# Batch 0's first stacks picked by TensorE, the end in two halves of the rows, the last batch but one finished by VectorE inside the last batch

## The chip, the core and the metric

The kernel runs on one core of a Trainium2 chip. A core has five engines that run their own instruction queues and meet at semaphores: TensorE (PE, matrix products into the eight banks of PSUM), VectorE (DVE), ScalarE (ACT), GpSimd (POOL) and SyncE (SP, which here issues most of the DMAs). The metric is the device time of one execution in microseconds. The kernel before takes 405.53 us, the median of 3 runs (405.22 to 406.51).

## The reference

Input x is 8 batches of 512 tokens of 128 channels, float32. One transformer layer is computed, with the normalization behind each sum:

```
q, k, v = x @ wq.T + bq, x @ wk.T + bk, x @ wv.T + bv     # 16 heads of 8
q, k    = rope(q), rope(k)                                # pairs (2i, 2i+1) rotated by the token's angle
att     = softmax(causal(q @ k.T / sqrt(8)))              # per head, 512 x 512
x       = layernorm(x + (att @ v) @ wp.T + bp)
xd, wd  = mx_fp6(x), mx_fp6(weight)                       # blocks of 32: amax/7.5 as scale, nearest E2M3 value, times scale
out     = layernorm(x + xd @ wd.T + bias)
```

## The kernel before

**Heads and stacks.** Queries and keys are projected in float32, rotated, and split into three bf16 parts (high, middle, low) whose sum is the float32 value. A score product then contracts over a stack of six pairs of parts times 8 channels, 48 rows, for a head, and two heads share the 128 partitions (rows 0 to 47 and 64 to 111). qs holds eight such pairs of heads, ks the same with zeros in the other head's rows (ks[:, s]). To get from part (row = channel and head) to the stack, each part is written to DRAM (`write_parts`, L346, three DMAs with copies) and read back in the stack's order (`stack`, `stack_pairs`, L373). For batch 0 pairs 0 and 1 are read first (`first_stacked`), then the other six. Two more rows in qs hold the negated row maximum in two bf16 parts (`send_max_rows`, L327, from `maxrow`), against rows of ones in ks (`stack_ones`).

**The loop.** Each batch has four groups of four heads, each group ten banks (slots k = 0 to 9). A slot does one `score_unit` (L533, with the causal mask added by L536) for the group two ahead, whose row maxima VectorE takes (L842) and splits (L862, L866), and one `softmax_bank` (L554), which ScalarE exponentiates into `prob` (L718) and GpSimd masks (L1077, in odd slots). In slots 0, 2 and 6 come the value products of the group before (L574), in float32, four heads side by side. Three banks serve the maxima, two the exponentials, one the values and two everything else ("misc"): projections of batch b+2, values' projection of b+1, transposes, the output projection, and the quantized linear layer. Where each of these stands is written out by hand: MISC for TensorE, ACT_AT, DVE_AT and POOL_AT for the others, as (group, slot). Each engine runs its queue strictly in that order.

**The back of a batch** runs one or two batches later: `norm_y` (division by the softmax's sum), transpose, output projection, first residual and normalization (statistics and moments on VectorE, `deviation` as a power on GpSimd, `shift` on VectorE, `norm` on ScalarE), quantization (`block_scales`, `binades` on VectorE, `over_scales`, `step_down`, `round_add`, `round_sub`, `dequantize` on GpSimd, `half_ulp` on ScalarE), transpose, linear layer, second residual and normalization, store.

**Ahead of the loop.** SP and ScalarE issue the loads. TensorE waits for `first_in` (xT of batch 0, all four weights, identity and mask, bias columns). VectorE waits besides for `const_in`, three transfers: cosine and sine, bias rows, and fw, the weights to be quantized. VectorE rotates and splits batch 0's q and k, takes v, quantizes fw (`quantize_weights`, twelve steps) and does part of batch 1's rotation, GpSimd the rest of that. Then come the score units of groups 0 and 1 and their maxima, and the loop begins.

**Behind the loop.** The last group's values, then in one line over all 512 rows: transpose, `norm_y`, transpose, projection, normalization (two tiles on ScalarE, two on VectorE by `norm_rest`), quantization on VectorE, transpose, linear, second normalization, store. Batch 6's transposed xd, linear layer, second normalization and store stand there too, in between.

## Time and profile before

| | |
|---|---|
| median of 3 runs | 405.53 us |
| the profiled execution | 406.07 us |
| its span, first to last instruction | 404.3 us |
| PE busy | 343.8 us, 85% |
| DVE busy | 320.6 us, 79% |
| ACT busy | 274.5 us, 68% |
| POOL busy | 241.1 us, 60% |

Busy time is from the page's first part. A share is an average over the start, the loop and the end, which differ. The profile calls a product or an operation by its line number, "out<-in" gives the names, and "idle before <-releaser" says how long the engine had stood still and what ended that, as the semaphores show it. DMA-issuing instructions stand on SPq and ACTq with their issue time only.

### The profile page before, as it was taken

Reading aid. Unit: us, or ns where it says so; the run is one execution under the profiler, and the core shown is the slowest. Engines: PE = TensorE matmul, PEld = TensorE weight load, DVE = VectorE, ACT = ScalarE, POOL = GpSimd, SP = SyncE. Lnnn points to the kernel's source line nnn. Section 1 sums busy time; section 2 is a strip of 40 time slices with the busy share of each in tenths; the row PEclk is TensorE's granted clock in tenths of the full one; section 3 lists DMA queues with packets and bytes.
Section 4 is the critical chain, followed back from the end, with each engine's and each line's share of the span. In section 5 each row is a group of like instructions: output and inputs, shape, how many; then the busy total and the mean of one; then the engine's idle time right before and its main releaser. Section 6 shows DMA issues by size and latency. Waiting matters only on the chain.

```text
span 404.3 us, 8050 instructions
## 1 busy us (share of the span) xinstructions
PE 343.8 (85%) x2785; PEld 183.6 (45%) x2817; DVE 320.6 (79%) x833; ACT 274.5 (68%) x534; POOL 241.1 (60%) x314
## 2 busy tenths in 40 slices
PE   3506899999999999999999999999999999987512
PEld 1103555455345644555455644554456445532301
DVE  2949988878988899889889898889988998852472
ACT  3240588777876887688867887688767776778131
POOL 7057167436784768665884788477854374548421
PEclk9658999999999999999999999999999999999955
DMA  4296522281208420750357031833065000100000
GB/s 172 90 224 181 119 44 81 83 193 19 80 26 190 79 97 11 185 106 2 106 146 148 2 105 63 182 50 106 3 159 106 29 1 2 30 28 27 1 26 28
DMA packets 27109, 33.69 MB, mean 83 GB/s; under 512 B 3136, under 2 KB 24032, under 8 KB 25696
## 3 DMA queue, kind: packets, MB, share of 16 engines
q1 hardware_dynamic: 25420, 31.20, 30.7%
q10 hardware_dynamic: 1648, 1.97, 2.0%
q8 instruction: 23, 0.38, 0.4%
q14 instruction: 18, 0.15, 0.1%
HBM read 17.96 MB, written 14.68 MB: 81 GB/s over the span
## 4 chain that ended last, share of the span: by engine, by line
PE 55%; DVE 14%; POOL 11%; ACT 9%; issue 5%; DMA 3%; POOLq 0%; SPq 0%; ACTq 0%; DVEq 0%
PE val_ps L574 13%; PE max_ps L533 11%; PE exp_ps L554 10%; DVE rowmax L842 7%; PE misc L503 5%; PE misc L489 5%; PE max_ps L536 5%; ACT prob L718 4%; PE misc L496 3%; POOL prob L1077 2%; POOL xq L461 2%; ACT x L735 2%; DMA ks<-k_parts 2%; POOL rot_a L444 2%; POOL rot_b L439 2%
## 5 line engine op out<-in xcount | busy, mean ns | idle before, releaser
L842 DVE TENSOR_REDUCE rowmax<-max_ps 128x1 f32<-128x384 f32 (+2 forms) x448 | 213.5, 528 | 29.8 <-PE max_ps L536 27.4
L718 ACT ACTIVATE prob<-exp_ps 128x512 f32<-128x512 f32 x320 | 185.6, 595 | 66.2 <-PE exp_ps L554 63.6
L1077 POOL TENSOR_SCALAR_AFFINE_SELECT prob<-prob 128x512 f32<-128x512 f32 (+1 forms) x160 | 87.2, 547 | 118.4 <-ACT prob L718 118.0
L554 PE MATMUL exp_ps<-qs,ks 128*128 128x512 bf16 (+2 forms) x510 | 120.8, 300 | 8.1 <-ACT prob L718 6.2
L533 PE MATMUL max_ps<-ks,qs 128*128 128x384 bf16 (+3 forms) x482 | 112.5, 300 | 11.7 <-DMA ks<-k_parts 9.6
L574 PE MATMUL val_ps<-prob,val 128*32 128x512 f32 (+3 forms) x1024 | 88.4, 441 | 0.5 <-issue 0.5
L533 PEld LDWEIGHTS max_ps<-ks,qs 128*128 128x128 bf16 x512 | 44.1, 98 | 87.5 <-issue 51.4
L536 PE MATMUL max_ps<-causal_bf,ident_bf 128*128 128x256 bf16 (+1 forms) x320 | 80.9, 253 | 2.2 <-DVE rowmax L842 0.5
L554 PEld LDWEIGHTS exp_ps<-qs,ks 128*128 128x128 bf16 x512 | 46.0, 98 | 38.8 <-ACT prob L718 21.8
L735 ACT ACTIVATE x<-x,nmr,rstd 128x128 f32<-128x128 f32 x60 | 28.7, 487 | 19.8 <-DVE nmr L903 19.8
L536 PEld LDWEIGHTS max_ps<-causal_bf,ident_bf 128*128 128x128 bf16 x320 | 31.6, 99 | 11.6 <-issue 0.3
L574 PEld LDWEIGHTS val_ps<-prob,val 128*32 128x32 f32 x1024 | 22.3, 108 | 24.1 <-issue 20.6
L692 ACT ACTIVATE rot_b<-misc,bcol 64x512 f32<-64x512 f32 x32 | 21.9, 683 | 10.6 <-PE misc L496 5.0
L444 POOL TENSOR_TENSOR rot_a<-rot_a,rot_b 128x512 f32<-128x512 f32 x14 | 17.8, 1270 | 17.9 <-DVE rot_b L439 17.1
L496 PE MATMUL misc<-xT,wT 128*128 128x512 f32 x32 | 20.1, 722 | 8.7 <-DMA wT<-proj_wT 5.0
L489 PE MATMUL misc<-tab,y_raw 128*128 128x128 f32 x128 | 20.0, 279 | 1.3
L724 ACT ACTIVATE y_raw<-val_ps 128x512 f32<-128x512 f32 x32 | 18.9, 592 | 2.1 <-PE val_ps L574 2.1
L822 DVE SCALAR_TENSOR_TENSOR rot_a<-misc,bcol,tab 128x512 f32<-128x512 f32 x16 | 12.0, 747 | 9.2 <-ACT rot_b L692 9.0
L489 PE MATMUL misc<-tab,rnd 128*128 128x128 f32 x32 | 5.6, 303 | 15.1 <-DVE rnd L467 12.4
L873 DVE RECIPROCAL rden<-misc 128x16 f32<-128x16 f32 x32 | 8.0, 249 | 12.1 <-PE misc L489 12.1
L1091 POOL TENSOR_TENSOR rstd<-vpe,half 128x4 f32<-128x4 f32 x16 | 16.4, 1022 | 1.3
L489 PEld LDWEIGHTS misc<-tab,y_raw 128*128 128x128 f32 x128 | 14.3, 141 | 5.4 <-ACT y_raw L724 5.2
(84 smaller groups left out, 355.1 us busy)
## 6 DMA issues: line engine op xcount, KB each, us to landing
qs<-q_parts SPq DMA_DIRECT2D x14, 384.0 KB
ks<-k_parts SPq DMA_DIRECT2D x14, 384.0 KB, 6.2
q_parts<-part SPq DMA_DIRECT2D x8, 384.0 KB, 2.6
k_parts<-part SPq DMA_DIRECT2D x7, 384.0 KB, 2.6
xT<-xT SPq DMA_DIRECT2D x8, 256.0 KB, 3.2
q_parts<-part SPq DMA_DIRECT2D x8, 256.0 KB, 2.9
x_res<-x SPq DMA_DIRECT2D x8, 256.0 KB, 3.0
y<-x SPq DMA_DIRECT2D x8, 256.0 KB, 2.7
```

The source lines that it names most:

```text
L444: eng.tensor_tensor(rot_a[:, which, :], rot_a[:, which, :], rot_b[:, which, :], ALU.add)\
L489: last = nc.tensor.transpose(use.ps[:, i * P:(i + 1) * P], src(i), ident)
L496: nc.tensor.matmul(use.ps[:, :], wT[:, w, :], xT[par][:, :], start=True, stop=True)\
L533: nc.tensor.matmul(bank[:, at:at + width], qs[par][:, p, i * P:width], ks[par][:, s, p, 0:width], start=at == 0, stop=False, skip_group_ch ...
L536: nc.tensor.matmul(diagonal, ident_bf[:, :], mask, start=False, stop=True, skip_group_check=True).then_inc(max_full, 1)
L554: last = nc.tensor.matmul(exp_ps[k % 2][:, at:at + T - j * P], ks[par][:, s, p, j * P:(j + 1) * P], qs[par][:, p, j * P:T], start=True, st ...
L574: last = nc.tensor.matmul(val_ps[32 * c:32 * c + VW, j * P:T], val[par][:, j, 4 * g + c, :], pr, start=j == 0, stop=j == 2, skip_group_che ...
L692: last = nc.scalar.activation(rot_b[to:to + 64, which, :], use.ps[at:at + 64, :], ACT.Identity, bias=bcol[at:at + 64, which:which + 1])
L718: nc.scalar.activation(prob[g % 2][:, k, :], exp_ps[k % 2][:, :], ACT.Exp, scale=EXP_SCALE).then_inc(exp_done, 1)
L735: one = nc.scalar.activation(h[:, i, :], h[:, i, :], ACT.Identity, bias=nmr[:, which, i:i + 1], scale=rstd[:, which, i:i + 1])
L842: return V.tensor_reduce(to, scores, X, ALU.max)
L1077: G.affine_select(out=at, in_=at, compare_op=ALU.is_ge, fill=0.0, base=0, pattern=pattern, channel_multiplier=-1).then_inc(masked, 1)
```

## The change

At the start, batch 0's first four pairs (of eight) no longer go through DRAM. A 0/1 matrix for each of q and k, pair and part (24 of 128x128, bf16, 786 KB, loaded into prob[1]) lets TensorE pick and place the rows; three products, one for each part, sum up to a stack in PSUM, and ScalarE (and VectorE for two) copy it into qs and ks. Loads are put into another order, fw and bias rows no longer hold VectorE, zero products (`keep_busy`) run on TensorE ahead of the projections and between picks. v of batch 0 gets its bias by a product and is copied by ScalarE. Batch 1's rotation goes to ScalarE and GpSimd. The quantization of the weights goes into batch 0, the transpose of the result to batch 1. In the last batch, batch 6 is normalized, quantized and finished inside the loop, by VectorE for what ScalarE and GpSimd did. Behind the loop every step is made twice, for tiles 0, 1 and tiles 2, 3, with banks of its own. Cut to its core:

```diff
@@ tables
-N_FIRST, N_CONST = 4, 3
+N_FIRST, N_LATE = 3, 2
+PICKS = ((0, 0), (0, 1), (1, 0), (1, 1), (0, 2), (1, 2), (0, 3), (1, 3))
+PICK_PS = (exp_ps[0], exp_ps[1], val_ps, max_ps[2], exp_ps[0], val_ps, exp_ps[1], exp_ps[0])
+PLACED_BEFORE = ((2, 1), (4, 2), (7, 2), (10, 2))
+MISC: ((3, 1), "xd_last"), ((3, 4), "linear_last")           # last batch only
+ACT_AT: "xd_last": (3, 2), "half_ulp_last": (2, 3), "weights": (0, 2)
+DVE_AT: "quantize_last": [(2, 1), (2, 3)], "norm_last": (3, 7), "weights": [(1, 4), (2, 6), (3, 2)]
+POOL_AT: "bias2_last": (3, 1), "bias1_last": (3, 7), "deviation_last": (3, 6)
@@ SP
 sp.dma_start(xT[0][:, :], xT_in[0]).then_inc(first_in, 16)
-sp.dma_start(wT[:, :, :], proj_wT).then_inc(first_in, 16)
 sp.dma_start(tab[:, 0:2 * T], tables[:, 0:2 * T]).then_inc(const_in, 16)
-sp.dma_start(xT[1][:, :], xT_in[1]).then_inc(x_loaded, 16)
+sp.wait_ge(first_in, 16 * N_FIRST)
+sp.dma_start(pick, picks).then_inc(pick_in, 16)
 stack_ones(sp, 0)
 write_parts(sp, 0, 0)
+write_parts(sp, 0, 1)                     # was on ACT's queue
 stack(sp, 0, 0, 0)                        # pairs 4 to 7 alone
+stack(sp, 0, 0, 1)                        # was on ACT's queue
+send_max_rows(sp, 0, 0, BEFORE["max"], 0)
+stack_ones(sp, 1)
 load_x(sp, 2, 0, BEFORE["v"])
 write_parts(sp, 1, 0)
 write_parts(sp, 1, 1)
-send_max_rows(sp, 0, 0, BEFORE["max"], 0)
-stack_ones(sp, 1)
+send_max_rows(sp, 0, 1, misc_use(0, "max", 0), 0)
+stack(sp, 1, 1, 0)
+stack(sp, 1, 1, 1)
...
@@ PE, start
+def pick_part(i, r):
+    which, p = PICKS[i]
+    pe.wait_ge((hi_done, mid_done, lo_done)[r], 1 + which)
+    one = nc.tensor.matmul(PICK_PS[i][:, :], pick_bf[:, which, p, r, :], part[:, which, r, :],
+                           start=r == 0, stop=r == 2, skip_group_check=True)
+    if r == 2: one.then_inc(picked, 1)
+pe.wait_ge(rowmax_cleared, 1)
+keep_busy(7)                              # 128x512 products of zeros
 pe.wait_ge(first_in, 16 * N_FIRST)
 project_front(0, BEFORE["q0"], WQ, 0)
 project_front(0, BEFORE["k0"], WK, 0)
-token_rows(BEFORE["v"], xT[0], wT[:, WV, :])
 project_front(1, BEFORE["q1"], WQ, 1)
-project_front(1, BEFORE["k1"], WK, 1)
+pe.wait_ge(pick_in, 16)
+for r in range(3):
+    for i in range(4):
+        pick_part(i, r)
+        if r == 0 and i == 1: keep_busy(4)
 for u in range(SLOTS):
     score_unit(0, 0, u, 0)                # units 0, 2 of groups 0, 1 wait for PLACED_BEFORE
+    # after u = 2: pick 4; 3: pick 5; 5: project k1; 6: pick 6; 7: pick 7
 for u in range(SLOTS):
     score_unit(0, 1, u, 0)
+    # after u = 2: turn_max(0, 0); 4 to 7: a quarter of first_values each
@@ ACT, start
-act.wait_ge(parts_out[which], PARTS_OUT[which] * f)      # in swap
+act.wait_ge(lo_done, 2 * f - 1 + which)                  # in swap
+act.wait_ge(parts_out[which], PARTS_OUT[which] * f)      # in split_hi
+loads in order: wT[0:2], bcol, identity and mask, xT[1], wT[2:4], brow, fw
+place_stack(0), (2, 0), (1), (3, 0); take_projection(1, q1); place_stack(4), (5, 0), (5, 1)
+take_projection(1, k1); place_stack(6), (7, 0), (7, 1); split_hi(1, 0); max_rows(0, 0)
+split_hi(1, 1); first_values; split_mid(1, 0); split_mid(1, 1)
@@ DVE, start
-dve.wait_ge(const_in, 16 * N_CONST)
+dve.wait_ge(const_in, 16)
 ... rotation and splits of batch 0 as before
-set_values(0, BEFORE["v"], 0)
-quantize_weights()
-rotate_cos(1, ...), rotate_sin(dve, 1, ...)              # q1 and k1
+place_key(2, 1)
+place_key(3, 1)
@@ POOL, start: after mid_done 2: memsets of val, qs[1]; cosine, sine, sum of q1 and k1
@@ last batch, DVE
+if (g, k) == DVE_AT["shift1"]: norm_all(b - 1, 0, x1, nmr1_done, x1_done)
+(2, 1): block_scales, over_scales   (2, 3): step_down, binades, round_add, round_sub, dequantize
+linear_last: add_residual, row_stats, moments   (3, 7): shift, norm_all
@@ last batch, PE, slot (3, 7)
+half_value_part(0, 0)
+half_value_part(1, 0)
@@ behind the loop, PE
+half_value_part(0, 1); half_value_part(1, 1); half_turn_y(0); half_value_part(1, 3); half_value_part(1, 2)
+half_turn_back(0); half_turn_y(1); half_project(0); half_turn_back(1); half_project(1)
+keep_busy(22)
+for h in range(2): half_turn_xd(h); half_multiply(h)
@@ behind the loop, DVE
+half_norm_y(0), (1); half_add(0), row_stats(0), moments(0); half_add(1)
+half_shift_row(0), half_norm(0); row_stats(1), moments(1); half_block_scales(0); half_shift_row(1)
+half_over_scales(0), half_step_down(0), half_binades(0); half_block_scales(1), half_over_scales(1)
+half_round(0); half_step_down(1), half_binades(1), half_round(1)
+half_add(0), row_stats(0), moments(0); half_add(1), row_stats(1), moments(1)
+half_shift_row(0), half_norm(0); half_shift_row(1), half_norm(1)
@@ behind the loop, POOL
+half_deviation(0, 0), (1, 0); half_bias(0), (1); half_deviation(0, 1), (1, 1)
@@ SP: the last batch is stored in two halves
```

## Rows read from the trace of the kernel before

**Rows 1.** Windows: start and length, busy us of each engine, clock, DMA share, GB/s.
```profile
0.00:29.70 29.70, 9.04 (x17) 3.18 (x18) 15.57 (x29) 11.13 (x16) 12.05 (x18) 0.71 0.57 162
44.00:88.00 44.00, 43.62 (x359) 22.90 (x362) 36.89 (x87) 34.95 (x67) 21.66 (x31) 1.00 0.38 93
2.50:5.00 2.50, 0.00 (x0) 0.00 (x0) 0.84 (x2) 1.28 (x1) 2.50 (x6) 1.00 0.98 321
```

**Rows 2.** Chain that ended last, start of the span: start us, us, what.
```profile
17.55 3.95 DMA q_parts<-part
...
23.23 6.33 DMA ks<-k_parts
```

**Rows 3.** Timeline of the start: start us, us, instruction, idle before and releaser.
```profile
2.21 0.45 ACTq L743 DMA_DIRECT2D fw<-ffn_w  x1
...
5.01 3.78 PE L496 MATMUL misc<-xT,wT 128*128 128x512 f32 x4 [5.01 <-DMA wT<-proj_wT]
...
7.12 1.38 ACT L692 ACTIVATE rot_b<-misc,bcol 64x512 f32<-64x512 f32 x2 [3.15 <-PE misc L496]
...
10.36 0.75 DVE L822 SCALAR_TENSOR_TENSOR rot_a<-misc,bcol,tab 128x512 f32<-128x512 f32 x1 [7.02 <-ACT rot_b L692]
...
15.86 1.47 DVE L454 TENSOR_TENSOR part<-rot_b,part 128x512 bf16<-128x512 f32 x2
...
30.42 6.33 DVE L842 TENSOR_REDUCE rowmax<-max_ps 128x1 f32<-128x512 f32 x14 [4.03 <-PE max_ps L536]
```

**Rows 4.** DMA issues: out<-in, queue, count, KB each, median us to landing.
```profile
ks<-k_parts ACTq DMA_DIRECT2D x2, 288.0 KB, 9.0
...
fw<-ffn_w ACTq DMA_DIRECT2D x1, 64.0 KB, 7.9
```

**Rows 5.** Timeline where the loop begins.
```profile
37.95 6.33 DVE L842 TENSOR_REDUCE rowmax<-max_ps 128x1 f32<-128x512 f32 x14 [0.71 <-PE max_ps L536]
...
44.51 2.20 ACT L718 ACTIVATE prob<-exp_ps 128x512 f32<-128x512 f32 x4 [6.67 <-PE exp_ps L554]
```

**Rows 6.** Timeline of the last batch and the end.
```profile
363.86 0.63 ACT L729 ACTIVATE mag<-xq 128x512 f32<-128x512 f32 x1 [0.81 <-POOL xq L461]
...
372.88 1.82 POOL L1077 TENSOR_SCALAR_AFFINE_SELECT prob<-prob 128x512 f32<-128x512 f32 x3
...
373.55 2.36 PE L574 MATMUL val_ps<-prob,val 128*32 128x512 f32 x32
...
379.53 1.16 PE L503 MATMUL misc<-wT,backT 128*128 128x128 f32 x8 [0.69 <-ACT backT L682]
...
384.22 0.16 DVE L903 SCALAR_TENSOR_TENSOR nmr<-mv,rstd 128x4 f32<-128x4 f32 x1 [0.17 <-POOL rstd L1091]
...
385.42 1.26 POOL L1098 TENSOR_TENSOR x_bias<-x,brow 128x512 f32<-128x512 f32 x1
385.49 1.22 DVE L903 SCALAR_TENSOR_TENSOR nmr<-mv,rstd 128x4 f32<-128x4 f32 x1 [0.47 <-POOL rstd L1091]
...
392.31 0.69 DVE L467 TENSOR_TENSOR rnd<-rnd,mxs 128x512 f32<-128x512 f32 x1
...
394.86 2.07 PE L503 MATMUL misc<-fwT,backT 128*128 128x128 f32 x8 [0.69 <-ACT backT L682]
...
400.66 0.88 ACT L735 ACTIVATE x<-x,nmr,rstd 128x128 f32<-128x128 f32 x2 [5.85 <-DVE nmr L903]
```

**Rows 7.** Groups of instructions by form: shapes, count, busy us, mean ns, idle before.
```profile
L439 POOL TENSOR_TENSOR rot_b<-rot_b,tab 128x512 f32<-128x512 f32 x12 | 15.3, 1274 | 0.0
...
L449 POOL TENSOR_TENSOR rot_b<-rot_a,part 128x512 f32<-128x512 f32 x14 | 16.2, 1160 | 0.0
...
L682 ACT ACTIVATE backT<-misc 128x512 f32<-128x512 f32 x16 | 9.6, 598 | 7.6 <-PE misc L489 7.6
...
L876 DVE TENSOR_TENSOR y_tok<-misc,rden 128x128 f32<-128x128 f32 x32 | 9.3, 292 | 1.1
```

**Rows 8.** Window where the granted clock falls, columns as in rows 1.
```profile
384.30:384.60 0.30, 0.00 (x0) 0.00 (x0) 0.26 (x2) 0.18 (x1) 0.22 (x2) 0.57 0.00 0
```

More of the change, by code:

```diff
@@ L240, in build_layer @@
         FRONT = ["q", "k"]
+        LAST = ["xd_last", "linear_last"]
         BACK = ["y_back", "project", "xd", "linear"]
@@ L253, in misc_order @@
             for (g, k), what in MISC:
+                if what in LAST and not last:
+                    continue
                 if what in FRONT and not has_front(b) or last and (what in ("v", "xd") or what == "max" and g == NG - 1):
                     continue
[L256 removed]
+                if first and (what in BACK or what == "y" and g == 0):
                     continue
[L258 to L262 removed]
+                order.append(((g, k), "weights" if what == "linear" and is_at(b, 1) else what))
             return order
@@ L633, in body @@
                     for k in range(SLOTS):
+                        ahead = first and g == 0 and k < 2
+                        if ahead:
+                            softmax_bank(b, g, k, par)
                         if g < 2:
@@ new lines, in half_turn, with half_rows @@
+            def half_turn(h, bank, ready, count, src, full):
+                pe.wait_ge(ready, count)
+                for i in range(2):
+                    last = nc.tensor.transpose(bank[:, i * P:(i + 1) * P], src(2 * h + i), ident)
+                last.then_inc(full, 1)
+            def half_rows(h, bank, ready, weights, full):
+                pe.wait_ge(ready, h + 1)
+                for i in range(2):
+                    at = 2 * h + i
+                    last = nc.tensor.matmul(bank[:, i * P:(i + 1) * P], backT[:, at * P:(at + 1) * P], weights,
+                                            start=True, stop=True)
+                last.then_inc(full, 1)
@@ L678, in _ @@
+            pe.wait_ge(exp_done, NG * SLOTS * B)
+            half_turn_y(1)
+            half_project(0)
+            half_turn_back(1)
+            half_project(1)
+            keep_busy(22)
+            for h in range(2):
+                half_turn_xd(h)
+                half_multiply(h)
         @block.scalar
@@ new lines, in half_row_stats, with half_row_moments @@
+            def half_row_stats(h, which, x, added):
+                dve.wait_ge(added, h + 1)
+                for i in range(2 * h, 2 * h + 2):
+                    last = V.bn_stats(stats[:, which, i, :], x[:, i, :])
+                last.then_inc(half_stats[which], 1)
+            def half_row_moments(h, which):
+                dve.wait_ge(half_stats[which], h + 1)
+                for i in range(2 * h, 2 * h + 2):
+                    last = V.bn_aggr(mv[:, which, i, :], stats[:, which, i, :])
+                last.then_inc(half_moments[which], 1)
@@ L934, in quantize_weights, with half_norm @@
+            def half_norm(h, which, x, done):
+                i = 2 * h + 1
+                dve.wait_ge(half_shift[which], h + 1)
+                V.tensor_scalar(x[:, i, :], x[:, i, :], rstd[:, which, i:i + 1], nmr[:, which, i:i + 1], ALU.mult,
+                                ALU.add).then_inc(done, 1)
+            def quantize_weights(steps):
                 amx, scl, inv = fw_s[:, 0, :], fw_s[:, 1, :], fw_s[:, 2, :]
@@ L1011, in body @@
                             add_residual(b - 2, misc_use(b, "linear"), x2, x1_bias, x1b_done)
+                        if first and (g, k) in DVE_AT["weights"]:
+                            quantize_weights(DVE_AT["weights"].index((g, k)))
                         if not first:
```

577 lines of the change are left out of this document (441 added, 136 removed).

## The prediction

> **What bounds the kernel now.** I read the windows first, then the chain of waits, and the timeline around each place that the diff touches. The windows [rows 1] divide the span. From 44 to 88 us TensorE (PE) is busy 43.62 of 44 us and VectorE (DVE) 36.89, with 7.1 idle: the loop over batches is TensorE's. In the first 29.7 us TensorE is busy for 9.04 only. So there is time to win ahead of the loop and behind it, and inside it nothing but what TensorE drops.
>
> The chain ahead of the loop [rows 2] holds batch 0's parts going to DRAM (17.55, 3.95 us) and back as stacks (23.23, 6.33 us). The timeline [rows 3] gives the compute before them: the projections at 5.01, ScalarE (ACT) swapping q's halves 7.12 to 8.50, VectorE's rotation from 10.36, its last split ending at 17.33; after them, the first row maximum at 30.42. Ahead of 10.36 the view names ScalarE, which was done with q at 8.50; fw, issued at 2.21, lands 7.9 us later [rows 3, 4], at 10.1. VectorE waits for all three of `const_in`, so it was this load.
>
> Then both groups of row maxima run at VectorE's pace, the second 37.95 to 44.28, and the first exponential stands at 44.51 [rows 5]. Behind the loop the steps stand in one line [rows 6]: masks to 374.70, values to 375.91, projection to 380.69, the quantization to 393.00, the last product from 394.86, normalization to 401.54. 2.8 us of store and end follow, to the span's 404.3.
>
> **The start.** The weights ahead of `first_in` are 128 KB instead of 256, but `bcol` keeps its place behind 128 KB on ScalarE's queue; I take -0.3 us (0 to -1). The Trainium skill ("Trainium Kernel Development and Optimization", Key Constraints) says that all issuing queues run on the same 16 DMA engines and that spreading issues saves issue time only; by it this term would be 0.
>
> The rotation no longer waits for fw: it can start 0.15 after the swap, at 8.65 instead of 10.36; with the 0.3 that is -2.0 us. VectorE's 6.97 us of rotation and splits are unchanged, so the last split ends near 15.3. The seven added matmuls, from 1.6 us on, end near 4.7 where the data arrive, so they hold nothing up. If they bring the clock up within q's projection, up to 0.9 more comes off (two projections took 3.78 us, [rows 3]); I take 0.3: 15.0.
>
> In place of the DRAM path, 17.33 to 29.69, stand the last pick (0.4 to 0.5), then VectorE's two key copies of some 0.69 each before its first maximum, ScalarE's copies beside them at 0.60 [rows 7]. 15.0 + 0.5 + 1.4 is 16.9 to 17.0 against 30.42: -13.4 us. SP's new wait for `first_in` holds back the pick matrices, and behind them only ones and parts that come later anyway. These matrices (786 KB, behind 1.66 MB, at the 321 GB/s of the first loads [rows 1]) land near 10.2; their first use is q's high part at some 11, and the last pick leaves 3 us more.
>
> What is late next is ScalarE. From 16.2 it has places 1 and 3 (1.2), q1's swap and copy (1.38 + 0.6), places 4, 5, 5 (1.8), k1 (2.0), 6, 7, 7 (1.8): done at 25.0. VectorE wants group 1's third unit at 17.0 + 6.33 + 0.45 + 1.3 = 25.1 and gets it 0.4 later. Its gap between the groups, 1.2 us, shrinks to 0.45, so group 1 ends at about 30.6 against 44.28: -13.7. The other path to the first exponential: k1 taken 23.3, GpSimd's (POOL's) cosine, sine and sum at 1.27, split on ScalarE, two rests at 1.16 [rows 7], the middle split: 30.3, against 44.51, -14.2. Queued behind ScalarE's waits here is that exponential alone. GpSimd's memsets behind its wait for `mid_done` (val, qs) end by 18.6, before q1 comes. TensorE's 24 picks, 5.2 us at full clock, lie beside VectorE's 12.7.
>
> SP's queue in its new order: q's and k's parts issued by 17.3, landed 3.95 behind, the rest of the stacks issued by 22.0. Batch 0's k stacks of 288 KB took 9.0 us [rows 4]; 192 KB should take 6 to 7, landing at 28.5, and by the full 9.0 at 31.0. They are wanted at 30.3. Behind them stand the maxima of group 0 (landed 29.3, wanted 29.4), x of batch 2, and batch 1's parts, which wait for GpSimd's splits at 31 to 32, no earlier than before; group 1's maxima, queued behind these, land near 37.5, wanted at 39.2; batch 1's stacks near 45, wanted at 49. Covered, the first narrowly. I take **-13.6** for the start, -15 to -10.5.
>
> **The loop.** Quantizing the weights moves from an idle stretch into batch 0, in three pieces of 1.0 to 1.3 us (four steps each, the 128x128 ones at 0.29 [rows 7]), beside 7.1 us of VectorE's idle time; three banks let TensorE run two units ahead. I take +0.4 (0 to 3.3, all of it uncovered). `split_hi` now waits for the parts of the batch before; they were issued some 30 us earlier, so nothing.
>
> **The last batch.** Norms leave ScalarE (4 x 0.4), but the half-ulp, now in slot 3 instead of 6 where it ran at 363.86 [rows 6], waits for VectorE's four norms, scales and product until about 361.5, with the next exponential queued behind it; the copy for `xd_last` adds 0.6 and the value parts brought to slot 7 add 1.0 on TensorE. The exponentials end some 0.7 later than before. GpSimd loses 3.8 us of rounding and gets `deviation_last` ahead of mask 3: it waits for the second residual's moments, about 372.3, and takes 1.3. Masks 3 and 4 then end near 374.2 and 376.1 (before 374.70), the last with `bias1_last` ahead of it.
>
> **The end.** In the old frame of time: half 0's values at 374.9, half 1's at 376.5 (375.91 before). With copies of half size taken as 0.4 (between 0.60 and half of it), the projections end at 378.0 and 379.4, against 380.69. VectorE is then the line: per half scales 0.9, product 0.4, step 0.4, binades 0.6, rounding 1.25 (0.69 for each whole operation before, 0.29 at a quarter of the size [rows 6, 7]), and sums, moments and norms of 1.9: 9 us of work, and some 2.0 of waits for GpSimd's power (1.0 whatever its size) and ScalarE: 390.3.
>
> One loss comes on top. At 385.49 VectorE's 128x4 product took 1.22 us, just while GpSimd added the bias (385.42, 1.26); the same product at 384.22 took 0.16 [rows 6]. Both half biases now run amid VectorE's steps, the first against `half_shift_row(1)`, on the chain. I count 0.9: 391.2, against 393.00. The Trainium skill ("SBUF — State Buffer", Who interferes with whom) calls this an exclusive lock when both engines read from SBUF through their shared port; the two rows agree with it, and without a lock the end would be 0.9 earlier.
>
> From there one half remains: transpose 0.35, copy 0.4, product 0.55 (2.07 for both at the low clock before), sum 0.4, statistics 0.8, power 1.3, shift and norm 0.7: 395.8, against 401.54. **-5.7** us for last batch and end together, -8 to -2.5.
>
> The clock fell to half (0.57 in the window of 384.3, [rows 8]) 3.7 us after the last matmul at 380.69. The 22 added matmuls end near 384.2, the next work comes at 388.2: just at that edge. I take it as still up; if not, the second half costs 0.7 more.
>
> **The sum.** 406.07 for the profiled execution - 13.6 + 0.4 - 5.7 = 387.2. It stood 0.54 above the median of 405.53, so 386.6 by the median; span 385.4.
>
> **Rivals.**
> - *The stacks' second leg.* Pairs 4 to 7, or what stands behind them on SP, come later than wanted. For it: the row of 9.0 us; against: a third less data. It decides once k lands after 30.3; 2 to 4 us, 389 to 391. Chance 0.16.
> - *The halves don't pay.* Twice the instructions, of which the power costs 1.0 at any size, more locks, late masks: the end gains 2.5 to 3, 389.5. 0.14.
> - *The clock is low* at the start's picks or at the end: +0.7 to +2, 388. For it, how near the edge is. 0.10.
> - *Better than summed*: clock up at q, no cost in the loop, no stalls between halves: 384. 0.08.
> - *Slower.* One mechanism: `split_hi` on ScalarE waits for the parts' transfers ahead of the exponentials queued behind it. In six batches it would have to cost over 3.2 us each to eat the 18.9; the time would be 406 and more. Against: the 30 us above. 0.02.
> - *It doesn't do what it says*: the first maxima still wait, for the DRAM path by way of SP's order. Then only the fw wait goes, 398 with the end's gain. 0.01.
>
> The forecast has 0.49, with its own range 384.5 to 389. The range for all is 383.5 to 391. A difference under 0.3% can't be told from none here: faster 0.96, same 0.02, slower 0.02, since all cases but the slow one end far below 405.
>
> **What would show it.** The first row maximum at 17, the end of group 1 near 30.6, the first exponential beside it. A wait for k_parts on TensorE at 30 would make the stack rival right; more than 0.92 us per unit in batch 0, the quantizing uncovered. At the end, all in the new frame (13.2 less): last projection near 366.2, last rounding near 378.0, last norm near 382.6, a clock of 1.00 in the last transposes. A median above 391 would make a term of the start wrong, or something in the loop that I don't see.

## The result

The changed kernel takes 394.22 us (median of 4 runs, 393.26 to 394.36) against 405.78 for the kernel before beside it (4 runs, 405.22 to 406.51): a ratio of 0.971, interval 0.969 to 0.973. That is 11.6 us faster where the forecast had 18.9 and a range that ended at 391. The profiled execution took 394.14 us with a span of 392.4, 11.9 less than before.

**Where the time was won and where it went.** ScalarE copies each group's values out of PSUM (y_raw<-val_ps), once per group (in the changed kernel batch 7's last group comes in two halves instead); the start of that copy is a mark that both traces have. The distance between the two traces at a mark is the lead of the changed kernel there. The first exponential stands at 32.88 against 44.51 and the copies of batch 0 at 48.41, 58.57, 69.31 and 79.45 against 59.44, 69.31, 78.44 and 88.47:

| stretch | lead at its end, us | forecast |
|---|---|---|
| start, to the first exponential | 11.6 | 13.6 |
| batch 0, group 0 / 1 / 2 / 3 | 11.0 / 10.7 / 9.1 / 9.0 | 13.2 behind the batch |
| batches 1 to 6 and group 0 of batch 7 | 9.15 | 13.2 |
| batch 7, last two copies | 8.2, 7.7 | 12.5 |
| end of the span | 11.9 | 18.9 |

So the 7.0 us that are missing are 2.0 at the start, 2.1 in batch 0, 0.8 in the last batch and 2.1 behind it. Six whole batches changed nothing.

Windows of the changed kernel, the first two those of [rows 1], the others to be held against [rows 8] (start and length, busy us of each engine, clock, DMA share, GB/s):

```profile
0.00:29.70 29.70, 24.25 (x92) 10.09 (x94) 21.71 (x37) 17.11 (x28) 19.22 (x23) 1.00 0.52 165
44.00:88.00 44.00, 41.70 (x354) 22.68 (x357) 38.87 (x93) 32.98 (x63) 23.02 (x32) 1.00 0.46 104
353.60:354.00 0.40, 0.40 (x2) 0.07 (x2) 0.37 (x2) 0.40 (x2) 0.00 (x0) 0.50 0.00 0
380.00:382.00 2.00, 0.00 (x0) 0.00 (x0) 1.83 (x7) 0.42 (x1) 0.00 (x0) 0.68 0.00 0
382.00:384.00 2.00, 1.15 (x4) 0.75 (x5) 1.86 (x6) 0.38 (x1) 0.00 (x0) 0.50 0.00 0
```

TensorE is busy 24.25 us of the first 29.7 where it was 9.04 (5.08 of that are the eleven products of zeros). But from 44 to 88 it is busy 41.70 of 44 instead of 43.62: the loop, full before, has 1.9 us more of holes. And twice in the last batch and end the clock is at the lower of its two levels. The 1.00 in the first row says nothing of the first products: the two projections in it took 3.78 us, and 1.98 in kernels (bcol_first below is one) whose trace has the clock at full level from 5.0 us on.

Chain of waits of the changed kernel, start and batch 1's stacks (start us, us, what):

```profile
1.23 4.75 DMA bcol<-bias_cols
6.02 2.09 PE misc L562 x2
...
40.69 9.65 DMA ks<-k_parts
```

The 1 KB of bias columns lands at 5.98 and holds the first projection; of the DRAM path of [rows 2] nothing is left ahead of the maxima, and fw, 7.9 us under way in [rows 4], holds nobody. Timeline of the start, with the places of [rows 3, 5] (start us, us, instruction, idle before and releaser):

```profile
6.02 3.78 PE L562 MATMUL misc<-xT,wT 128*128 128x512 f32 x4 [1.60 <-DMA bcol<-bias_cols]
...
9.66 0.75 DVE L1086 SCALAR_TENSOR_TENSOR rot_a<-misc,bcol,tab 128x512 f32<-128x512 f32 x1 [4.18 <-ACT rot_b L892]
...
12.61 1.01 PE L709 MATMUL exp_ps<-part,prob 128*128 128x512 bf16 x2
13.42 1.91 PE L729 MATMUL max_ps<-rowmax 128*128 128x512 bf16 x4
...
17.52 0.69 DVE L1328 CAST ks<-val_ps 48x512 bf16<-48x512 f32 x1 [0.89 <-PE val_ps L709]
...
18.88 2.48 DVE L1106 TENSOR_REDUCE rowmax<-max_ps 128x1 f32<-128x512 f32 x4
...
25.02 1.29 DVE L1106 TENSOR_REDUCE rowmax<-max_ps 128x2 f32<-128x512 f32 x2 [0.22 <-PE max_ps L604]
...
26.70 6.32 DVE L1106 TENSOR_REDUCE rowmax<-max_ps 128x1 f32<-128x512 f32 x14
...
32.88 1.77 ACT L920 ACTIVATE prob<-exp_ps 128x512 f32<-128x512 f32 x3
```

The mechanism is the foreseen one: the rotation waits for ScalarE and no longer for fw, the DRAM path is gone from in front of the first maxima (18.88 against 30.42), and the gap between the two groups of maxima has shrunk from 1.2 to 0.4.

Timeline of batch 0 around the second piece of the quantization (the four steps from 57.21 to 59.91):

```profile
50.80 0.22 PE L604 MATMUL max_ps<-causal_bf,ident_bf 128*128 128x128 bf16 x1 [0.54 <-DMA ks<-k_parts]
...
57.71 1.09 DVE L1314 TENSOR_SCALAR x_bias<-x_bias 128x128 f32<-128x128 f32 x1
58.84 0.75 DVE L1315 SCALAR_TENSOR_TENSOR x_bias<-x_bias 128x128 f32<-128x128 f32 x1
...
57.57 1.15 POOL L515 TENSOR_TENSOR rot_b<-rot_a,part 128x512 f32<-128x512 f32 x1
58.81 0.64 POOL L1475 TENSOR_SCALAR_AFFINE_SELECT prob<-prob 128x512 f32<-128x512 f32 x1
...
61.07 0.22 PE L604 MATMUL max_ps<-causal_bf,ident_bf 128*128 128x128 bf16 x1 [1.19 <-POOL prob L1475]
```

TensorE stands twice, 0.54 us for batch 1's stacks (landed at 50.34) and 1.19 us behind VectorE, whose 128x128 operation L1314 took 1.09 us beside GpSimd's L515. (The view names GpSimd as the last releaser there; but the stand is gone in the kernel without the quantization, below, whose GpSimd does the same work.)

The last batch and the end of the changed kernel, with the places of [rows 6]; first ScalarE and TensorE around the half ulps, then VectorE and GpSimd at batch 6's normalization, then the second half:

```profile
352.38 0.63 ACT L931 ACTIVATE mag<-xq 128x512 f32<-128x512 f32 x1 [1.11 <-DVE xq L527]
...
353.55 0.61 PE L622 MATMUL exp_ps<-qs,ks 128*128 128x128 bf16 x2 [1.83 <-ACT prob L920]
354.08 1.51 PE L642 MATMUL val_ps<-prob,val 128*32 128x128 f32 x16
...
366.64 1.28 POOL L1484 TENSOR_TENSOR x_res<-x_res,brow 128x512 f32<-128x512 f32 x1
...
366.72 2.37 DVE L1174 TENSOR_SCALAR x<-x,rstd,nmr 128x128 f32<-128x128 f32 x4
...
373.29 4.70 PE L856 MATMUL max_ps<-qs,ident_bf 128*128 128x512 bf16 x21
...
376.45 0.72 POOL L1592 TENSOR_TENSOR x_bias<-x,brow 128x256 f32<-128x256 f32 x1
...
376.51 0.68 DVE L1236 SCALAR_TENSOR_TENSOR nmr<-mv,rstd 128x2 f32<-128x2 f32 x1 [0.35 <-POOL rstd L1584]
...
385.91 1.22 PE L832 MATMUL exp_ps<-fwT,backT 128*128 128x128 f32 x4 [0.47 <-ACT backT L1002]
...
389.67 0.49 ACT L1009 ACTIVATE x<-x,nmr,rstd 128x128 f32<-128x128 f32 x1 [0.70 <-DVE nmr L1236]
```

Three things to see. ScalarE stands 1.11 us for VectorE's xq with the next exponential queued behind, TensorE then stands 1.83, and the 16 value products after it take 1.51. Four normalizations of 128x128 take 2.37 us beside GpSimd's bias; the same four took 1.12 at 349.23. And a 128x2 product takes 0.68 beside a half bias (0.16 at 374.19, with GpSimd idle).

### The profile page after: what moved, and what is told of

It reads as the page before. It is cut to its first block, busy times and chain, and to the rows that moved or that the text cites. A ratio compares the mean times of both kernels' runs of the same rounds, so it can differ in the third digit from the quotient of the medians.

```text
span 392.4 us, 8276 instructions
## 1 busy us (share of the span) xinstructions
PE 358.0 (91%) x2864; PEld 190.8 (49%) x2898; DVE 330.9 (84%) x859; ACT 280.0 (71%) x544; POOL 240.3 (61%) x317
## 4 chain that ended last, share of the span: by engine, by line
PE 53%; DVE 16%; POOL 12%; ACT 8%; issue 5%; DMA 5%; SPq 1%; POOLq 0%; ACTq 0%; DVEq 0%
PE val_ps L642 12%; PE max_ps L601 10%; PE exp_ps L622 9%; DVE rowmax L1106 6%; PE misc L555 5%; PE misc L569 5%; PE max_ps L604 5%; PE misc L562 3%; ACT prob L920 3%; DMA ks<-k_parts 2%; POOL prob L1475 2%; POOL part L520 2%; POOL xq L527 2%; POOL rot_a L510 2%; POOL rot_b L505 2%
## 5 line engine op out<-in xcount | busy, mean ns | idle before, releaser
L642 PE MATMUL val_ps<-prob,val 128*32 128x512 f32 (+1 forms) x992 | 86.7, 445 | 0.5 <-issue 0.5
L937 ACT ACTIVATE x<-x,nmr,rstd 128x128 f32<-128x128 f32 x48 | 23.4, 488 | 6.9 <-DVE nmr L1167 6.9
L562 PE MATMUL misc<-xT,wT 128*128 128x512 f32 x32 | 19.1, 689 | 2.4 <-DMA bcol<-bias_cols 1.6
L505 POOL TENSOR_TENSOR rot_b<-rot_b,tab 128x512 f32<-128x512 f32 x14 | 17.8, 1270 | 0.0
L520 POOL TENSOR_TENSOR part<-rot_b,part 128x512 bf16<-128x512 f32 x14 | 16.2, 1158 | 1.1 <-ACT part L905 1.1
L515 POOL TENSOR_TENSOR rot_b<-rot_a,part 128x512 f32<-128x512 f32 x14 | 16.2, 1158 | 0.0
L1490 POOL TENSOR_TENSOR rstd<-vpe,half 128x4 f32<-128x4 f32 x14 | 14.3, 1021 | 1.1
```

Source lines behind the costliest of these rows:

```text
L505: eng.tensor_tensor(rot_b[:, which, :], rot_b[:, which, :], sin, ALU.mult).then_inc(sine_done, 1)
L520: eng.tensor_tensor(part[:, which, 2, :], rot_b[:, which, :], part[:, which, 1, :], ALU.subtract).then_inc(lo_done, 1)
L562: nc.tensor.matmul(use.ps[:, :], wT[:, w, :], xT[par][:, :], start=True, stop=True)\
L642: last = nc.tensor.matmul(val_ps[32 * c:32 * c + VW, j * P:T], val[par][:, j, 4 * g + c, :], pr, start=j == 0, stop=j == 2, skip_group_che ...
```

## The experiments

The kernel before had a median of 406.11 us beside the first four, 405.61 beside the next four, 405.41 and 405.25 beside the last six. Most medians of single edits differ by less than their intervals tell apart, so each is read by its own stretch of the trace, and the ratios are compared only where they are far apart.

| kernel | median (range), us | ratio to before (interval) |
|---|---|---|
| changed | 394.22 (393.26 to 394.36) | 0.971 (0.969 to 0.973) |
| end_undone | 397.02 (396.84 to 398.1) | 0.978 (0.975 to 0.980) |
| bcol_first | 393.22 (392.44 to 393.91) | 0.968 (0.965 to 0.970) |
| keep_start_11 | 393.5 (392.76 to 394.05) | 0.969 (0.966 to 0.971) |
| keep_end_38 | 393.93 (392.71 to 394.17) | 0.969 (0.966 to 0.971) |
| keep_end_0 | 393.83 (392.46 to 395.98) | 0.972 (0.968 to 0.976) |
| no_quant | 392.06 (391.89 to 393.48) | 0.968 (0.965 to 0.970) |
| quant_spread | 392.99 (392.27 to 393.54) | 0.969 (0.967 to 0.972) |
| stack_halves | 394.15 (392.81 to 394.46) | 0.973 (0.970 to 0.975) |
| half_ulp_4 | 392.76 (392.38 to 393.08) | 0.969 (0.968 to 0.971) |
| bias_early | 393.51 (392.65 to 393.94) | 0.971 (0.969 to 0.972) |
| picks_early | 394.52 (393.27 to 394.65) | 0.973 (0.971 to 0.975) |
| spread_halves | 391.95 (390.92 to 392.16) | 0.966 (0.964 to 0.968) |
| all_seven | 388.52 (387.93 to 389.41) | 0.959 (0.957 to 0.961) |
| all_nine | 387.67 (386.84 to 387.99) | 0.956 (0.954 to 0.958) |

**end_undone**: the changed start and loop, with the last batch and the end of the kernel before.

> The changed start and batch 0 with the old last batch and the old end. The marks of the two traces (ScalarE's copies of the values) say that the changed kernel is 11.0 us ahead of the old one at batch 0's first group, 9.0 from batch 1 on, 9.15 in batch 7's first, and 11.9 at the end. Theory A (start and end add up, each costs what its marks say): 9.1 us below the kernel before, 396.6, so the end brought 2.4 to 2.9. Theory B (the old end would have given the time back, because the early start meets the old order of the last batch): less than 8, 398 or more.

397.02 us, span 395.2 against 392.4. The new last batch and end are worth 2.8 us, half of the 5.7 in the forecast. The lead stays at 9.1 to the last copy here, so the 1.5 us that the changed kernel loses between group 0 and the last copy of batch 7 belong to the new last batch.

**bcol_first** and **keep_start_11**, the start:

```diff
-act.dma_start(wT[:, 0:2, :], ...)
 act.dma_start(bcol[:, :], bias_cols)
+act.dma_start(wT[:, 0:2, :], ...)
```
```diff
-keep_busy(7)
+keep_busy(11)
```

> The changed kernel with the bias columns issued ahead of the weights on ScalarE's queue. In the changed kernel bcol lands at 5.98, 4.75 us after its issue at 1.23, and releases TensorE's first projection at 6.02. Theory A (bcol waits for its place among the packets of 128 KB ahead of it): with it first, first_in is set by the weights or xT, near 4.9 to 5.2, first row maximum near 18.0 instead of 18.88, time 0.9 us less. Theory B (the loads as a whole set it: the same bytes share the same DMA engines, whatever the order): first_in at 5.8 to 6.0, no change beyond 0.2 us.

> The changed kernel with 11 instead of 7 zero products ahead of the projections, so that TensorE is busy from 1.25 us until the data arrive at 6.0 (7 end at 4.42, and TensorE then idles 1.6 us). Theory A (that gap keeps the clock at half: projections took 3.78 us for two, the picks 0.43 each): the clock is up at 6.0 or within q's projection, two projections take 1.9 to 2.6 us, the picks 0.22, first row maximum at 17.2 to 17.8 instead of 18.88, 1.1 to 1.7 us less. Theory B (zero products leave the clock low, whatever their number): the projections again 3.78 us, the time unchanged or 0.1 more, since 11 end near 6.0.

Timeline of bcol_first, TensorE and VectorE at the start:

```profile
5.90 1.98 PE L562 MATMUL misc<-xT,wT 128*128 128x512 f32 x4 [1.48 <-DMA wT<-proj_wT]
...
8.59 0.75 DVE L1086 SCALAR_TENSOR_TENSOR rot_a<-misc,bcol,tab 128x512 f32<-128x512 f32 x1 [3.11 <-ACT rot_b L892]
...
12.11 1.03 PE L709 MATMUL exp_ps<-part,prob 128*128 128x512 bf16 x2 [1.53 <-DMA prob<-picks]
```

With the bias columns first they land at 3.63 and the weights behind them at 5.86: whichever of the two stands second holds the first product, at 5.90 instead of 6.02. It was not the place of that one load (theory B). The projections ran at the full clock here (1.98 us instead of 3.78), and the rotation came 1.07 us earlier, but the first maximum only 0.37 (18.51), because the pick matrices, issued at 5.87 behind `first_in`, land at 12.06. In keep_start_11 the loads land later (products from 6.40), the projections take 1.98, and the first maximum is at 18.21; theory A held for the projections, not for the picks, over which the clock is at 0.50 again (from 11.32). With seven zero products and the same start the projections took 1.98, 2.56, 3.41, 3.65 or 3.78 us in other kernels, the first product came between 5.99 and 6.39, and the first maximum between 17.84 and 19.54. What these two runs moved lies inside that spread, but for the 0.1 us of the first product in bcol_first. The 1.98 came in all three kernels with eleven and in two of twelve with seven, which speaks for eleven and doesn't prove it.

Whatever the start won, about 0.3 us of it reached batch 0's third group: the first maximum was 0.37 and 0.67 us earlier, the copy of group 2 0.31 and 0.35 (69.0 in both, 69.31 in the changed kernel). In half_ulp_4, whose start is the unchanged one, 1.05 us at the first maximum left 0.25.

**picks_early**:

```diff
-sp.wait_ge(first_in, 16 * N_FIRST)
 sp.dma_start(pick, picks).then_inc(pick_in, 16)
```

> SP no longer waits for the first loads ahead of the pick matrices (786 KB), so these are on the rings at about 2.3 us. Theory A: all loads share the same engines, the bias columns and projection weights land up to 2.4 us later than 5.98 and the first row maximum comes 1 to 2.4 us later than 18.9; the time rises by 0 to 1 us, as part of a loss at the start is absorbed in batch 0. Theory B: each queue goes on by itself, the first projections stay at 6.0, the picks are there earlier than wanted, and the time is unchanged within 0.4 us.

The second half of the weights lands at 9.40 instead of 7.19, far outside what other runs of that order show (7.15 to 7.48), though it is on ScalarE's queue and the pick matrices are on SyncE's: the loads share, which is theory A's mechanism. What it costs isn't shown: the first product at 6.44 and the first maximum at 19.53 are what spread_halves has with the unchanged start (6.39, 19.54), and the median is 394.52. Nor was there anything to win, as the picks that landed at 10.98 in the changed kernel were early enough while the rotation was late.

**no_quant** (the quantization of the weights is left out, the plain weights are transposed), **quant_spread** and **stack_halves**, the loss in batch 0:

```diff
-"weights": [(1, 4), (2, 6), (3, 2)]            # four steps in each slot
+"weights": [(0, 5), (0, 7), (1, 1), ...]       # quant_spread: twelve slots, one step in each
```
```diff
+for half in range(2):                          # stack_halves: pairs 0 to 3, then 4 to 7
+    stack(sp, 1, 1, 0, half); stack(sp, 1, 1, 1, half)
+# score units of groups 0, 1 of batch 1 wait for the first half alone
```

> The changed kernel without the quantization of the weights: the twelve steps are left out and the plain weights are transposed instead. Theory A (in batch 0 two pieces meet GpSimd's operations: the piece at 57.2 takes 2.7 us for 1.1 of work, and TensorE waits 1.2 us behind it): batch 0's marks of the third group 1.0 to 1.3 us earlier, time 1.0 to 1.4 less. Theory B (VectorE's idle time covers the pieces, the 1.6 us lost in that group are all due to batch 1's stacks): 0.3 us or less.

> The changed kernel with the twelve steps one to a slot over batch 0 instead of three pieces of four. Theory A (a piece of 2.7 us is longer than the two units that three banks let TensorE run ahead, single steps of 0.3 to 1.1 are not): as without quantization within 0.3 us, so 0.8 to 1.3 less than the changed kernel. Theory B (VectorE's total is what counts): no gain, within 0.3.

> The changed kernel with batch 1's stacks read in two halves, pairs 0 to 3 first, and TensorE's first score unit of batch 1 waiting for these alone. In the changed kernel k's stack lands at 50.34 after 9.65 us, and TensorE waits 0.54 us at 50.8, with its load of weights waiting longer. Theory A (this wait is the stacks' and costs 0.5 to 1.0 us, and the lead of 11.0 us at the first group could not be kept beyond batch 1's arrival): third group's mark 0.5 to 1.0 earlier. Theory B (VectorE's quantizing delays that group anyway, so that an earlier stack shifts the wait to it): 0.2 or less, since the piece at 57.2 follows GpSimd's splits in time.

The time from the copy of group 0 to that of group 2 of batch 0 tells them apart; the kernel before needs 19.0 us for it:

| kernel | group 0 to 1 | group 1 to 2 | sum |
|---|---|---|---|
| before | 9.87 | 9.13 | 19.0 |
| changed | 10.16 | 10.74 | 20.9 |
| stack_halves | 9.99 | 10.75 | 20.7 |
| no_quant | 10.29 | 9.13 | 19.4 |
| quant_spread | 10.69 | 9.13 | 19.8 |
| spread_halves | 9.86 | 9.13 | 19.0 |
| all_seven | 9.86 | 9.13 | 19.0 |

Without the quantization the step from group 1 to 2 takes the 9.13 us of before: the three pieces cost 1.6 us there, where I had put 0.4 on all of them. (The median is 2.2 us less, but 1.1 of that is the clock in the last batch, see half_ulp_4.) In quant_spread the same operation runs where GpSimd has none beside it. Timeline of quant_spread, VectorE and TensorE:

```profile
48.40 0.22 DVE L1314 TENSOR_SCALAR x_bias<-x_bias 128x128 f32<-128x128 f32 x1
...
51.15 0.38 PE L601 MATMUL max_ps<-ks,qs 128*128 128x512 bf16 x1 [0.85 <-DMA ks<-k_parts]
```

It takes 0.22 us instead of 1.09, and group 2 is whole. What is left is TensorE's 0.85 us for batch 1's stacks (landed at 50.90). stack_halves alone keeps the loss of group 2, its third copy being 0.26 earlier than the changed kernel's: theory B's side, within the spread of the start.

**spread_halves**, both edits, asks whether these are two losses in a row.

> Two of the seven edits alone: the weights quantized one step per slot, and batch 1's stacks in two halves. Alone, the first kept the lead between groups 1 and 2 of batch 0 but lost 0.8 us ahead of group 1, the second left 1.7 us between groups 1 and 2. Theory A: these are two losses in a row, each showing only once the other is gone, and with both edits the lead stays at 11 us from group 0 to group 3: 1.9 us less than the changed kernel by its marks, about 392.2 by the median, or 391 if the last batch keeps its clock. Theory B: what the seven edits kept in batch 0 came from the clock at the start (its first maximum was earlier), and here the lead at group 2 is 9.5 to 10.2 as with the spreading alone, about 393.

The lead is 10.39, 10.40, 10.40, 10.29 at the four copies of batch 0: nothing is lost. Theory A, and the clock is out as an explanation, since the first maximum was late in this run (19.54). One thing explains why the single edits looked small: in the ten kernels that read batch 1's stacks whole and their picks late, the last of them landed between 49.98 and 51.04 us, and half_ulp_4, 1.05 us ahead at the first maximum, had it only 0.26 earlier. A TensorE that comes earlier waits longer (0.54 us in the changed kernel, 1.12 there), so this landing took most of what a start had won.

**half_ulp_4** and **bias_early**, the last batch:

```diff
-"half_ulp_last": (2, 3)
+"half_ulp_last": (2, 4)
```
```diff
-"bias1_last": (3, 7)
+"bias1_last": (3, 3)
```

> Only half_ulp_last moves, from slot (2, 3) to (2, 4), so one more exponential stands ahead of it on ScalarE. Theory A: in the changed kernel ScalarE stands 1.11 us for VectorE's xq with that exponential queued behind it, TensorE then stands 1.83 us, and in the profiled execution the granted clock fell to 0.50 behind this stand (16 value products of a turn 1.51 us instead of 0.86). Without the stand the lead over the kernel before stays at 9.0 us or more at groups 1 and 2 of the last batch (8.20 and 7.67 now) and the time falls by 0.7 to 1.3 us, to 393.2 or less. Theory B: VectorE is the line in the last batch and gets its half ulps 0.6 us later, so the clock stays up but the end moves by no more than 0.3 us.

> Only GpSimd's bias1_last moves, from slot (3, 7) to (3, 3). Theory A: its 1.28 us beside VectorE's last normalization of batch 6 (366.64) is what stretched that from 1.12 to 2.37 us on the chain; alone it takes 1.12 to 1.2 again and the time falls by 0.9 to 1.2 us, to about 393.1. Theory B: the masks and values of the second half are late anyway: at most 0.3 us.

Timeline of half_ulp_4, TensorE, to be set against the rows at 354.08 and 353.55 above, and of bias_early, VectorE:

```profile
351.88 0.86 PE L642 MATMUL val_ps<-prob,val 128*32 128x128 f32 x16
353.30 0.88 PE L622 MATMUL exp_ps<-qs,ks 128*128 128x128 bf16 x4 [0.56 <-ACT prob L920]
```
```profile
367.10 1.45 DVE L1174 TENSOR_SCALAR x<-x,rstd,nmr 128x128 f32<-128x128 f32 x4
```

From batch 7's group 0 to its last copy the kernels take one of three times: 16.75 us in all three that have the half ulps one slot later (the kernel before: 16.78); 17.17 or 17.18 in six that keep them in their place and whose value products ran at full clock behind the stand; 18.05 to 18.26 in the other five, in which the clock was at 0.50 for a while after it (the changed kernel's own trace among them). So the stand costs 0.4 us, and 0.9 to 1.1 more when the clock falls in it or just behind it, which it did in 5 profiled executions of 11. Theory A.

In bias_early the four normalizations take 1.45 us instead of 2.37, and from the last copy to the end of the span it is 26.8 us instead of 27.8: 0.9 won where it was looked for. Theory A by the trace; the median, 393.51, can't show it, since this run lost 0.6 us more of lead in batch 0 than the changed kernel, where its stacks landed at 50.93.

**keep_end_0** and **keep_end_38**, the zero products behind the projections (22 in the change):

> The changed kernel without the 22 products behind the last projection. Theory A (they end 4.4 us before TensorE is needed, too early to keep the clock up): the same time within 0.3 us, the transposes again 0.69 and products 1.22. Theory B (they do keep something up, or TensorE's single clock step was already shorter by them): 0.5 us or more longer.

> The changed kernel with 38 instead of 22 zero-work products behind the last projection. 22 end at 378.0, the granted clock is 0.50 from 381 on, the next transpose starts at 382.38. 38 would end near 381.5, ahead of it. Theory A (the low clock costs the end about 1.6 us: transposes 0.69 instead of 0.38 twice, products 1.22 instead of 0.71 twice, one behind the other on TensorE): last norm 1.6 us earlier, time 1.3 to 1.6 less. Theory B (VectorE's rounding sets the end, TensorE's part is hidden by it): 0.5 or less.

Timeline of keep_end_38, the second half's products:

```profile
383.43 0.71 PE L832 MATMUL max_ps<-fwT,backT 128*128 128x128 f32 x4 [0.47 <-ACT backT L1002]
...
385.80 1.22 PE L832 MATMUL exp_ps<-fwT,backT 128*128 128x128 f32 x4 [0.47 <-ACT backT L1002]
```

With none the end is as long as with 22 (27.8 us from the last copy in both): the 22 bring nothing, as the clock has fallen by the time the work comes either way. With 38 the first half ran at full clock, the last product did not, and 0.2 us came off (27.5): theory B. It is less than the lower clock had cost TensorE there, as VectorE rounds half 1 beside half 0's products.

**all_seven**: bcol_first, keep_start_11, keep_end_38, stack_halves, quant_spread, half_ulp_4 and bias_early together.

> Seven edits together: bias columns ahead of the weights, 11 instead of 7 products of zeros at the start, 38 instead of 22 at the end, batch 1's stacks in two halves, the quantization of the weights one step per slot, half_ulp_last in (2, 4), bias1_last in (3, 3). If the losses that I read stand in a row on TensorE's line and the chain (quantizing 1.0, half ulp 0.8, bias 1.0, start 0.3, clock at the end 0.3), 3.4 us less than the changed kernel: about 390.8. If they cover each other, 392 or more.

388.52 us, 5.7 less than the changed kernel, and 2.3 better than the sum that I had expected. By the spans it is 392.4 - 386.2 = 6.2: 1.15 at the first copy, 1.9 in batch 0, 0.0 in the six batches, 1.5 in the last and 1.65 behind it. 1.1 of the last batch's 1.5 is the clock that didn't fall. The start's gain passes at last, though its size is one that the unchanged start gives too (half_ulp_4's first copy was 1.07 us earlier). The last product runs at the full clock as well. That alone is 0.75 of the 1.65: up to the last rounding this kernel and bias_early are alike behind the last copy (19.1 us), and at the end they are 26.1 and 26.8. Timeline of all_seven, TensorE at the start and the end:

```profile
11.91 0.60 PE L716 MATMUL exp_ps<-part,prob 128*128 128x512 bf16 x2 [1.25 <-DMA prob<-picks]
...
380.17 0.71 PE L839 MATMUL exp_ps<-fwT,backT 128*128 128x128 f32 x4 [0.47 <-ACT backT L1009]
```

**all_nine**: two more.

```diff
 # GpSimd: behind the loop instead of in slot (3, 6), ahead of the last mask
+deviation(B - 2, 1, mv2_done, vpe2_done, rstd2_done)
 # VectorE: norm_all of batch 6 in (3, 7) gone; ScalarE, between its two halves' norms:
+norm(B - 2, 1, x2, range(NT), nmr2_done, x2_done)
```

> The seven edits, and two more in the last batch: GpSimd's power for batch 6's second normalization (1.22 us with its sum) behind the last mask instead of ahead of it, and those four normalizations on ScalarE between its two halves' norms, where it stands 2.3 us, instead of on VectorE ahead of batch 7's first half. Theory A: the last mask ends 1.2 us earlier, TensorE's stand of 0.63 us ahead of the values goes, and VectorE takes the first half at once: the line from the last mask to the projections is 1.0 to 1.3 us shorter, about 387.3 us. Theory B: the exponentials of the last slots, not the masks, set the values, or ScalarE's four norms push its first-half rounding back, and no more than 0.3 us is won: 388.2 or more.

Timeline of all_nine, GpSimd's last mask and VectorE's first operation on half 0:

```profile
363.39 0.64 POOL L1482 TENSOR_SCALAR_AFFINE_SELECT prob<-prob 128x512 f32<-128x512 f32 x1 [1.17 <-ACT prob L927]
```
```profile
364.20 0.21 DVE L1210 RECIPROCAL rden<-max_ps 128x8 f32<-128x8 f32 x1 [0.71 <-PE max_ps L831]
```

Window of all_nine over its first picks (columns as in the windows above):

```profile
12.30:15.60 3.30, 3.30 (x8) 1.11 (x9) 3.07 (x5) 1.86 (x3) 0.45 (x1) 0.50 0.00 0
```

VectorE now waits for TensorE at half 0, and the last mask for ScalarE's exponential. From the last copy to the end of the span it is 24.9 us instead of 26.1, the 1.0 to 1.3 of theory A. This run's first copy was 1.1 us later than all_seven's, with the picks at the low clock (the first two took 1.04 us, 0.60 in all_seven), so the spans are alike (386.3, 386.2); the median, 387.67, is 0.85 lower. This is the fastest kernel of the study, 17.6 us below the kernel before beside it.

## Why the prediction missed

The direction came out, and so did the mechanisms of the gain, the clock at q's projection excepted. The sizes did not: 18.9 us in the sum, 11.9 in the spans. The steps that failed are the sizes of all three terms. The start was put at -13.6 and measured -11.6 (later loads, low clock). The loop was put at +0.4 and measured +2.5 (the lock between VectorE and GpSimd, and batch 1's stacks, which had been called in time). Last batch and end were put at -5.7 and measured -2.8 (a fall of the clock, the batch 6 normalization beside GpSimd's bias, a late last mask).

- **First loads, -0.3: wrong sign, +1.0.** The first product is at 6.02, not 4.7, in spite of half the weights. I had priced the 128 KB that were removed and not the order: whichever of the first weights and the bias columns stands second on ScalarE's queue now lands at 5.9 to 6.0, where before the weights' whole 256 KB had landed at 4.96. The new order also issues the 512 KB of cosine and sine 0.45 us earlier (1.26 instead of 1.71); no run tells which load it was, so the cause is open. The Trainium skill's rule that I weighed ("Trainium Kernel Development and Optimization", Key Constraints), by which all queues share 16 engines, agrees with picks_early, where 786 KB on SyncE's queue held weights on ScalarE's back by 2.2 us. The 0 that I took from it for this term missed as well.
- **Rotation released by ScalarE: right**, and 1.3 us later than forecast for that one reason. Fw is gone from its wait.
- **Clock, -0.3 at q's projection: wrong.** Projections took the 3.78 us of before, and the picks and their four zero products ran at the low clock too: the first maximum is 18.88, 1.9 late, 1.3 of it the loads; the other 0.6 I put down to this. I had a rival for it (chance 0.10, 388) but priced it as one event; it is there at the start, in the last batch and at the end.
- **The picks lie beside VectorE's maxima: nearly.** Group 0's maxima wait 1.1 us in all for TensorE, which has picks, k1's projection and score units in one line. The gap between the groups is 0.39 against 0.45. Together: group 1 ends at 33.02 (30.6 forecast), the lead at the first exponential is 11.6.
- **Stacks' second leg.** Batch 0's second stacks came in time (k's landed at 26.44, wanted at 30.3). The "batch 1's stacks near 45, wanted at 49" was the failure: k's second was issued at 40.69, 9.65 us under way, and landed at 50.34. The prediction gives no working for its 45; with the 6.2 us that these stacks took in the kernel before (median) it would have been 46.9, in time. In the kernel before q's and k's were issued 7.8 us apart (40.55, 48.30), here 1.2 (39.12, 40.34), so they travel together; no run tests whether that made them slow. It cost 0.3 to 1.2 us from group 0 to 1, by how early TensorE came, and cancelled most of what is won ahead of it.
- **Quantization, +0.4 of 0 to 3.3: mis-sized, 1.6 in group 2 alone** (no_quant). The cover that I named, 7.1 us of VectorE idle in 44 and two units of lead, is an average; piece two stands as 2.7 us in one place, because 128x128 operations that I priced at 0.29 took 1.09 and 0.75 beside GpSimd. My own sign for it, more than 0.92 us per unit, came: 1.07 in group 2. I had counted this lock at the end of the kernel and not here.
- **Last batch, exponentials 0.7 late: 1.5 late.** The wait of ScalarE for xq was foreseen (0.4 us by the runs), what TensorE's clock does behind it wasn't (1.1).
- **Behind the last copy: 4.2 us won instead of 6.4.** Of the marks that the prediction named, the last projection ends at 373.2 instead of 366.2, the last rounding at 384.7 instead of 378.0, the last norm at 390.2 instead of 382.6. The last copy was 4.8 late already, so 2.2 were lost on the way to the projections. 0.9 of that is batch 6's normalization beside GpSimd's bias (bias_early), which the prediction had in the right slot and never held against its own lock rule; another 0.95 goes with the two edits of all_nine, which take GpSimd's power from in front of the last mask and the normalization from VectorE. From projection to rounding 0.3 came back: the 0.9 counted for half biases is there (0.52 on L1236, 0.32 on the step of half 0), but the power that I put at 1.0 whatever its size, from rows of 128x4 alone, took 0.71 at 128x2. Behind the rounding 0.75 is the low clock. I took the clock as still up "just at that edge"; it had fallen, the 22 products changed nothing, and the price of 0.7 that I gave for it was the right one.
- **The slow rival and "doesn't do what it says"** fell with the first maximum and with six batches at a constant lead. *Better than summed* fell too. *The halves don't pay* is nearest to what happened, at the end: 2.8 us won, as its 2.5 to 3 said; but the reasons were those above, and with them mended last batch and end win 7.1 (all_nine, from batch 7's first copy).

Each of the three terms came inside its own range (-15 to -10.5, 0 to 3.3, -8 to -2.5), nearer the unfriendly end in all of them. Added up, these ranges would have reached 395.8; the range of 383.5 to 391 left no room for all of them to be off at once, which is what happened.

## What to carry to other kernels

Ahead of a loop that one engine fills, the next fixed event inside it (here a landing at 50.0 to 51.0 us) decides how much of a shorter start arrives: look for it before pricing the start, and don't judge single edits while it stands. When work moves on to VectorE, put each piece beside what GpSimd does in that slot, not into the average of idle time, and one step in each slot rather than four. A stand of under 2 us in front of TensorE cost more than itself when the clock fell in it; let an engine that might wait do the queued exponential first.

## What the runs showed of the hardware

- A 128x128 tensor_scalar took 1.09 us beside a GpSimd tensor_tensor and 0.22 alone; 128x2 products 0.68 and 0.16; and a tensor_tensor of two SBUF operands 0.74 and 0.42. This agrees with the Trainium skill ("SBUF — State Buffer", Who interferes with whom). In the chain of waits it shows as "issue" time in front of the VectorE operation, 1.16 us at 366.76, not as a wait.
- GpSimd's power isn't 1.0 us at any size: 1.02 for 128x4, 0.71 for 128x2.
- With one and the same start the two first projections took 1.98 to 3.78 us from run to run, and the first maximum came between 17.84 and 19.54 us. The profiled execution of a kernel is one throw of this: a difference of under 1.7 us between the first maxima of two traces says nothing about an edit.
- TensorE's clock fell from 1.00 to 0.50 during a stand of 1.83 us in front of it, or up to 1.3 us behind it, in 5 profiled executions of 11, and stayed at 1.00 in the other 6.
- A load of 1 KB took 4.75 us to land among 1.66 MB of others, and 2.83 where it was the first on its queue (bcol_first). This agrees with the Trainium skill ("DMA: Bandwidth & Descriptors", Queues, rings and completion order), by which a transfer's semaphore write lands only behind every earlier write of the same DMA engine, whichever queue it came from: size says little about when a small load is ready.
